# GNN node update on one core: z_in rows of the parked node groups by one-hot products before parking, one ring for all gathers, edge bias on ScalarE

## What was changed

The z_in rows of the 45 groups that will be parked are no longer gathered. z_in (512 x 256) is loaded once into SBUF; for each such group TensorE spreads the 125 in-degrees over the partitions, VectorE compares them with the 512 row numbers, and four products of the one-hots with the table pick the rows, which VectorE adds to `base` ahead of the parking. The side work is planned again: the histogram first, then picks, then the node work in three batches. The other 155 gathers go through one ring of 33 places, whose first 18 do not wait for the scatters to land. ScalarE writes bias times out-degree into PSUM and the W_sum product is accumulated onto it, in place of VectorE's bias addition. The segments have other sizes (the first 25 quads where it had 40), and the first chunk of keys is 100 columns where it was 160.

```diff
-HEAD = 160
+HEAD = 100
...
-SEGMENT_QUADS = (40, 150, 105, 70, 51)
+SEGMENT_QUADS = (25, 160, 105, 75, 51)
...
-PIECE_END = 6
+PIECE_END = 4
...
-GUEST_GATHERS = 18
-GUEST_LEAD = 12
+SPARE_GATHERS = 18
+TABLE_AT = 4
+PICK_AT = 10
...
+LAST_BATCH = 75
...
-BUDGET = 5.5
+BUDGET = 5.3
...
-BASE = (0.8, 1.4, 2.5)
-COST = {"keys": (8.0, 0.0, 0.0), "totals": (0.42, 0.43, 0.0), "starts": (2.0, 0.0, 0.0), "lists": (8.0, 2.0, 0.0),
-        "hist": (0.85, 1.1, 0.0), "stats": (0.62, 0.0, 0.0), "degrees": (2.0, 0.0, 0.0), "indegrees": (0.3, 0.0, 0.0),
-        "clear": (0.0, 0.0, 2.5), "node": (2.3, 0.0, 1.3), "piece2": (0.78, 0.75, 0.0)}
+BASE = (0.7, 1.2, 2.5)
+COST = {"keys": (8.0, 0.0, 0.0), "totals": (0.33, 0.35, 0.0), "starts": (2.0, 0.0, 0.0), "lists": (8.0, 2.0, 0.0),
+        "hist": (0.7, 1.0, 0.0), "stats": (0.62, 0.0, 0.0), "degrees": (2.0, 0.0, 0.0), "indegrees": (0.3, 0.0, 0.0),
+        "clear": (0.0, 0.0, 2.5), "node": (2.3, 0.0, 1.3), "piece2": (0.75, 0.66, 0.0), "pick": (1.1, 3.0, 0.0)}
...
-    batches = ((0, GUESTS), (GUESTS, NW))
+    batches = ((0, ROW_SLOTS), (ROW_SLOTS, LAST_BATCH), (LAST_BATCH, NW))
...
-    put(8, ("lists", 0, 0))
+    put(4, ("lists", 0, 0))
...
-        put(3 * i, ("keys", i, 0))
+        put(3 * i - 1, ("keys", i, 0))
...
-        if left and q >= quad0[s] + 10:
-            for _ in range(min(-(-len(left) // max(1, quad0[s + 1] - 5 - q)), len(left))):
+        if left and q >= quad0[s] + (6 if s == 0 else 10):
+            for _ in range(min(-(-len(left) // max(1, quad0[s + 1] - 4 - q)), len(left))):
...
-        for line in ("node", "hist"):
+        if not todo["hist"] and hist_end == NQ:
+            hist_end = q
+        for line in ("hist", "pick", "node"):
             while q >= KEYS1 and todo[line]:
                 kind, b, part = todo[line][0][1]
-                if kind == "degrees" and NW - len(todo["stats"]) < (GUESTS, NW)[b]:
+                if kind == "pick" and (q < hist_end + PICK_AT or b < GUESTS and NODES - len(todo["node"]) < b + 3):
+                    break
+                if kind == "degrees" and NW - len(todo["stats"]) < batches[b][1]:
...
-                if kind == "node" and part % 2 and b % X_WINDOWS == 0 and b <= GUESTS:
+                if kind == "pick" and b > 0 and b % X_WINDOWS == 0:
...
-    after = [x[1] for kind in ("piece", "hist", "node") for x in todo[kind]]
+    after = [x[1] for kind in ("piece", "hist", "node", "pick") for x in todo[kind]]
...
-    tail_adds = sorted([(4 + w * (ahead + 20) // ROW_SLOTS if w < ROW_SLOTS
-                         else ahead + BACK_LAG + (w - ROW_SLOTS) * (NW - BACK_LAG - 5) // GUESTS, "z_in", w) for w in range(NW)]
-                       + [(ahead + BIAS_LAG + w, "bias", w) for w in range(NW)]
+    tail_adds = sorted([(2 + w * (ahead + Z_LAG) // ROW_SLOTS, "z_in", w) for w in range(ROW_SLOTS)]
                        + [(ahead + ADD_LAG + w, "product", w) for w in range(NW)]
                        + [(ahead + Z_LAG + w, "z_out", w) for w in range(NW)])
     added = {(kind, w): n + 1 for n, (_, kind, w) in enumerate(tail_adds)}
 
-    guests = [("z_in", w) for _, kind, w in tail_adds if kind == "z_in" and w >= ROW_SLOTS]
-    others = [(kind, w) for _, kind, w in tail_adds if kind == "z_out" or kind == "z_in" and w < ROW_SLOTS]
-    step_of = {(kind, w): at for at, kind, w in tail_adds}
-    lead = {g: step_of[g] - ahead if n < GUEST_GATHERS else GUEST_LEAD for n, g in enumerate(guests)}
-    z_order = sorted(guests + others, key=lambda g: (step_of[g] - lead.get(g, 0), g[0] == "z_out"))
-    ring_of = {g: (ring, n, order_) for ring, order_ in enumerate((others, guests)) for n, g in enumerate(order_)}
+    z_order = [(kind, w) for _, kind, w in tail_adds if kind in ("z_in", "z_out")]
+    z_turn = {g: n for n, g in enumerate(z_order)}
+    PLACES = SPARE_GATHERS + GATHERS
...
-        z_places = ([z_rows[:, i, :] for i in range(GATHERS)],
-                    [area_[:, i * D:(i + 1) * D] for area_ in (dst_parts[:, :, :].rearrange("p k t -> p (k t)").bitcast(F32),
-                                                               key_f, gate_normed) for i in range(GUEST_GATHERS // 3)])
+        z_area = dst_parts[:, :, :].rearrange("p k t -> p (k t)").bitcast(F32)
+        z_table = z_area[:, 0:KZ * D].rearrange("p (c d) -> p c d", c=KZ)
+        z_hot = z_area[:, KZ * D:KZ * D + KZ * NODE_P].rearrange("p (c n) -> p c n", c=KZ)
+        assert KZ * (D + NODE_P) <= NTP
...
+        z_places = [area_[:, i * D:(i + 1) * D] for area_ in (z_area, key_f, gate_normed) for i in range(SPARE_GATHERS // 3)] + [
+            z_rows[:, i, :] for i in range(GATHERS)]
         ident = sb("ident", [P, P])
...
-                sp.wait_ge(s_node, (i + 1) * X_WINDOWS)
+                sp.wait_ge(s_pick_added, (i + 1) * X_WINDOWS)
...
+                if q == min(hist_end + TABLE_AT, NQ - 1):
+                    sp.wait_ge(s_in_deg, 1)
+                    sp.dma_start(z_table, z_in.rearrange("(c p) d -> p c d", p=P)).then_inc(s_z_table, 16)
...
-            wait_scattered(pool, NT)
             pool.wait_ge(s_node, NW)
-            for kind, w in z_order:
-                ring, n, order_ = ring_of[kind, w]
-                places, landed = z_places[ring], s_z_row[ring]
+            pool.wait_ge(s_pick_added, GUESTS)
+            pool.wait_ge(s_row_key, NLOAD + 1)
+            for n, (kind, w) in enumerate(z_order):
+                place = n % PLACES
                 table, index = {"z_in": (z_in, deg_i), "z_out": (z_out, out_i)}[kind]
                 if kind == "z_out":
                     pool.wait_ge(s_out_deg, w // COUNTED + 1)
-                if n >= len(places):
-                    pool.wait_ge(s_added, added[order_[n - len(places)]])
-                g.indirect_dma_start(places[n % len(places)][0:NODE_P, :], None, table[:, :],
+                if n >= PLACES:
+                    pool.wait_ge(s_added, added[z_order[n - PLACES]])
+                elif n == SPARE_GATHERS:
+                    wait_scattered(pool, NT)
+                g.indirect_dma_start(z_places[place][0:NODE_P, :], None, table[:, :],
                                      bass.IndirectOffsetOnAxis(index[0:NODE_P, w:w + 1], 0)
-                                     ).then_inc(landed[n % len(places)], 16)
+                                     ).then_inc(s_z_row[place], 16)
...
-                v.tensor_scalar(deg_i[0:LOC, :], ps_in_count, DEG - 1.0, None, ALU.min).then_inc(s_in_deg, 1)
+                v.tensor_scalar(deg_i[0:LOC, :], ps_in_count, DEG - 1.0, None, ALU.min)
+                v.tensor_scalar(deg_h[0:LOC, :], ps_in_count, DEG - 1.0, None, ALU.min).then_inc(s_in_deg, 1)
+
+            def pick(w):
+
+                if w > 0:
+
+                    dve.wait_ge(s_spread, w + 1)
+                    dve.wait_ge(s_node, w)
+                    row = base[0:NODE_P, w - 1, :]
+                    v.tensor_tensor(row, ps_pick, row, ALU.add).then_inc(s_pick_added, 1)
+                if w < GUESTS:
+                    dve.wait_ge(s_spread, w + 1)
+                    v.tensor_tensor(z_hot, ps_spread.unsqueeze(1).to_broadcast([P, KZ, NODE_P]),
+                                    bins[:, :].unsqueeze(2).to_broadcast([P, KZ, NODE_P]), ALU.is_equal).then_inc(s_pick_hot, 1)
...
-                if kind == "bias":
-                    dve.wait_ge(s_summed, piece0[NS - 1] + ahead + w + 1)
-                    last = v.scalar_tensor_tensor(out=row, in0=rows_b[0:NODE_P, 4, :], scalar=acc[0:NODE_P, w, F:SUM], in1=row,
-                                                  op0=ALU.mult, op1=ALU.add)
-                elif kind == "product":
+                if kind == "product":
                     dve.wait_ge(s_y, w + 1)
                     last = v.tensor_tensor(row, ps_y[w % 2][0:NODE_P, 0:D], row, ALU.add)
                 else:
-                    ring, n, _ = ring_of[kind, w]
-                    places = z_places[ring]
-                    dve.wait_ge(s_z_row[ring][n % len(places)], 16 * (n // len(places) + 1))
-                    last = v.tensor_tensor(row, places[n % len(places)][0:NODE_P, :], row, ALU.add)
+                    place = z_turn[kind, w] % PLACES
+                    dve.wait_ge(s_z_row[place], 16 * (z_turn[kind, w] // PLACES + 1))
+                    last = v.tensor_tensor(row, z_places[place][0:NODE_P, :], row, ALU.add)
                 last.then_inc(s_added, 1)
 
             def hot_rows(q):
...
+            dve.wait_ge(s_pick_added, GUESTS)
...
+            def bias(w):
+
+                act.wait_ge(s_summed, piece0[NS - 1] + ahead + w + 1)
+                if w == 0:
+                    act.wait_ge(s_y_bank, 1)
+                elif w >= 2:
+                    act.wait_ge(s_added, added["product", w - 2])
+                a.activation(ps_y[w % 2][0:NODE_P, 0:D], rows_b[0:NODE_P, 4, :], ACT.Identity,
+                             scale=acc[0:NODE_P, w, F:SUM]).then_inc(s_bias, 1)
+
             for w in range(NW):
```

(118 more changed lines are left out.)

## The program it belongs to

```python
in_deg  = minimum(segment_sum(ones, dst), 511)
out_deg = minimum(segment_sum(ones, src), 511)
sum3d   = segment_sum(edge_attr @ W_sum + b_sum, src)
cent_term = sigmoid(centralities @ W_cent + b_cent)      # [12500,1] @ [1,256]
vor_term  = sigmoid(voronoi_values @ W_vor + b_vor)
out = x + h + z_in[in_deg] + z_out[out_deg] + cent_term + vor_term + sum3d
```

## Where the time went without the edit

| what | value |
|---|---|
| time, median of 3 (lowest to highest) | 2478.01 us (2474.7 to 2479.3) |
| profiled execution: its time, its span | 2478.2 us, 2476.4 us |
| GpSimd (POOL) busy | 1861.0 us, 75% |
| VectorE (DVE) busy | 1796.1 us, 73% |
| TensorE (PE) busy | 1702.8 us, 69% |
| ScalarE (ACT) busy | 775.3 us, 31% |
| scatters, GpSimd L498, x1660 | 1606.6 us busy, 530.4 us idle before them |

### One profiled run, no edit

One profiled execution on the slowest core, in us unless ns is written; L12 is line 12 of the kernel. 1 busy time (PEld: TensorE's weight loads), 2 busy tenths in 40 slices (PEclk: granted clock), 3 DMA queues, 4 the chain that ended last, 5 costly groups with the idle time before them and its releaser, 6 DMA issues.

```text
span 2476.4 us, 42540 instructions
## 1 busy us (share of the span) xinstructions
PE 1702.8 (69%) x9095; PEld 1232.6 (50%) x9095; DVE 1796.1 (73%) x6055; ACT 775.3 (31%) x3973; POOL 1861.0 (75%) x1869
## 2 busy tenths in 40 slices
PE   4653876755556766687777766977776876677676
PEld 1212554434333544465555544755555655556565
DVE  6444766777786778787787785876675865677887
ACT  3432332344443244343333342332322333000111
POOL 4777777777777777777777777777777777777886
PEclk6765786665556655798898887998887999798978
DMA  4334874445566444676776766887776977798986
GB/s 133 106 106 121 229 205 129 132 132 147 182 180 183 144 131 124 201 219 203 213 213 200 217 184 179 258 239 216 213 210 187 278 236 218 188 224 204 250 211 174
DMA packets 499627, 465.49 MB, mean 188 GB/s; under 512 B 74023, under 2 KB 459181, under 8 KB 499372
## 3 DMA queue, kind: packets, MB, share of 16 engines
q1 hardware_dynamic: 417326, 313.53, 47.2%
q0 software_dynamic: 78752, 136.44, 17.4%
q10 hardware_dynamic: 3294, 12.80, 1.6%
HBM read 332.60 MB, written 129.73 MB: 187 GB/s over the span
## 4 chain that ended last, share of the span: by engine, by line
POOL 53%; issue 19%; DMA 13%; DVE 6%; PE 5%; ACT 2%; SPq 1%; DVEq 1%; POOLq 0%; ACTq 0%
POOL sorted L498 52%; DMA edge_ring<-in_edge_attr_dram 4%; DMA sorted<-edge_ring,pos_i 4%; DMA edge_ring<-in_L_gnn_z_out_dram,out_i 3%; PE bank L967 2%; DMA piece_ring<-sorted 2%; DVE hot_n L655 1%; ACT junk L848 1%; DVE acc L680 1%; DVE base L772 1%; SPq L393 1%; PE bank L922 1%; POOL edge_ring L515 0%; DVE base L767 0%; POOL dst_parts L515 0%
## 5 line engine op out<-in xcount | busy, mean ns | idle before, releaser
L498 POOL DMA_INDIRECT sorted<-edge_ring,pos_i x1660 | 1606.6, 968 | 530.4 <-issue 490.7
L967 PE MATMUL bank<-piece_ring,hot_n 128*125 128x129 f32 x5320 | 967.1, 332 | 213.0 <-DVE hot_n L655 206.2
L967 PEld LDWEIGHTS bank<-piece_ring,hot_n 128*125 128x125 f32 x5320 | 832.9, 226 | 399.0 <-DVE hot_n L655 350.4
L655 DVE SCALAR_TENSOR_TENSOR hot_n<-bank,wkey,piece_ring 128x250 f32<-128x250 f32 x1330 | 626.5, 471 | 151.3 <-DMA piece_ring<-sorted 124.2
L848 ACT ACTIVATE junk<-bank,mark_col 128x100 bf16<-128x100 f32 x1664 | 548.5, 341 | 253.3 <-PE bank L951 252.5
L680 DVE TENSOR_TENSOR acc<-bank,acc 125x129 f32 x1330 | 378.6, 285 | 56.7 <-PE bank L967 42.6
L855 ACT ACTIVATE edge_ring<-key_f 128x5 f32<-128x5 f32 x332 | 70.5, 212 | 1095.5 <-DMA edge_ring<-in_edge_attr_dram 1093.9
L957 PE MATMUL bank<-hot_w,after_b 128*128 128x400 bf16 x416 | 172.7, 415 | 300.0 <-ACT junk L848 299.4
L848 ACT ACTIVATION_READ_ACCUMULATOR junk<-bank,mark_col 128x1 f32 x1664 | 337.0, 203 | 0.0
L992 PE MATMUL bank<-hot_dl,hot_dh 128*125 128x100 bf16 x1661 | 220.3, 278 | 169.5 <-DVE hot_dh L590 162.2
L786 DVE CAST pos_i<-pos_f 128x4 int32<-128x4 f32 x416 | 79.0, 190 | 334.2 <-ACT junk L848 329.7
(11 more groups left out here) (107 smaller groups left out, 1175.1 us busy)
## 6 DMA issues: line engine op xcount, KB each, us to landing
piece_ring<-sorted SPq DMA_DIRECT2D x1330, 130.0 KB
edge_ring<-in_edge_attr_dram SPq DMA_DIRECT2D x332, 320.0 KB
sorted<-edge_ring,pos_i POOLq DMA_INDIRECT x1660
base<-in_x_dram SPq DMA_DIRECT2D x20, 560.0 KB
out_dram<-base ACTq DMA_DIRECT2D x19, 560.0 KB
out_dram<-base SPq DMA_DIRECT2D x9, 560.0 KB
base<-out_dram SPq DMA_DIRECT2D x9, 560.0 KB
edge_ring<-in_L_gnn_z_out_dram,out_i POOLq DMA_INDIRECT x100, 5.7
```

Source lines behind the costliest of these rows:

```text
L498: g.indirect_dma_start(rows, bass.IndirectOffsetOnAxis(index, 0), edge_ring[:, slot, at, :], None).then_inc(s_scatter[slot], 16)
L655: v.scalar_tensor_tensor(out=hot_n[:, n % HOT_SLOTS, 0:G, :], in0=iota_ps.unsqueeze(1).to_broadcast([P, G, LOC]), scalar=wkey[:, s % 2, c: ...
L967: last = t_.matmul(to, hot_n[:, n % HOT_SLOTS, k, :], piece_ring[:, n % PIECE_SLOTS, k, 0:SUM], start=(k == 0), stop=(k == ROW_GROUPS[s] - 1))
```

## Forecast, written ahead of the run

GpSimd's scatters set the pace until about 2140 us; then a tail of some 335 us with GpSimd gathering nearly without a break and DMA at 98%. Sum: 2478 - 45 - 4 + 3 + 1 = 2433 us, range 2412 to 2458.

## Measured

New time over old: 0.9768, so faster.

The changed kernel takes 2418.79 us (median, 2416.03 to 2423.78), against 2477.22 us for the kernel before on the same chip: a ratio of 0.9768, 95% interval 0.9757 to 0.9778, or 58 us less.

The account below looks back on a forecast made before the run.

Parts of the forecast that it names:

- GpSimd sets the second half of the tail: Tail from about 2250 us: GpSimd issues a gather about every 1.5 us nearly without a break.
- the 98% and 246 GB/s: Tail's second half: DMA share and rate the prediction read beside GpSimd's gathers, with VectorE at 42 of 50 us.
- The price of 1.58 us per gather: Tail: 33 parked-group gathers cost 42.2 us busy and 10.1 us before them, so the 45 cost about 71 us.
- GpSimd and VectorE alone would let the tail shrink by 60 us or more: Tail: about 71 us of GpSimd gathers and VectorE's bias and z_in additions go, allowing 60 us or more.
- The additions' 19 us: Tail: VectorE loses 45 z_in additions for parked groups, about 19 us.
- the bias' 48 us: Tail: VectorE loses 100 bias additions at 478 ns, 48 us.
- DMA moves only 5.8 MB less, 23 us; between the two I take 45 us: Tail: bytes saved give 23 us at 246 GB/s, GpSimd and VectorE 60 or more; 45 us taken between.
- The byte term: Tail: DMA moves only 5.8 MB less, worth 23 us at 246 GB/s.
- The 18 early gathers add a few us: Tail: the 18 early gathers add a few us to the 45 us gain.
- 15 fewer one-hots, 4.4 us; the crowded totals may take that back; picks 3 us: Start: one-hots at 0.29 us save 4.4 us, 160 totals in 15 quads may undo it; main part: picks lose 3 us.
- 1 us of loss that it gives no source for: Last term of the sum, +1 us, not explained in the prediction's text.
- The other side, a scatter stream held up by 60 us: Main part: picks and crowded totals delay TensorE's stream and scatters 60 us or more, leaving 2495 us; slower 0.07.

## Looking back

### Why the prediction was right, and which term was too small

**The main cause.** GpSimd's gathers paced the second half of the tail, from the first z_out gather on: one started every 1.63 us in the mean, 1.28 us of it busy, with gaps of 0.3 us for nearly all. With the 45 gathers for the parked groups left out and nothing else changed, the kernel before went from 2475.99 to 2440.56 us: 35 of the 58 us, most of them in the second half (in the two traces, whose spans differ by 38 us, 26 in the second half, 11 in the first and 2 ahead of the tail). VectorE's part was second: with the 45 additions left out too it took 2433.50 us, 7 less, and in the changed kernel the move of the bias to ScalarE is worth about 7 us (2426.07 us with it put back). The 7 us between 2433.50 and 2426.07 belong to the shorter start, the one ring of 33 places, the order of the additions and the picks together, and were not told apart.

**"GpSimd sets the second half of the tail": right.** The bias move alone, 100 instructions of 478 ns less on VectorE, gave only 11 us while all gathers stood, and VectorE's waits for gathered z_out rows doubled from 20 to 40 us in 150. GpSimd's pace over the same 133 gathers fell from 1.63 to 1.55 us, which is those 11 us. Two readings behind the statement are off: a gather "about every 1.5 us" is 30 in 50 us in the window from 2300 to 2350 us that it rests on, one per 1.67, and the 98% and 246 GB/s are those of the busiest 50 us, where the 150 us around them had 91% and 228 GB/s. The price of 1.58 us per gather, which entered the sum, is read rightly.

**"GpSimd and VectorE alone would let the tail shrink by 60 us or more": right in direction, and 54 us came.** No saving counts in full. GpSimd lost 71 us and the time fell by 35: in the second half VectorE then ran 142 of 150 us, and in the first GpSimd was done early and waited 21 us for out-degrees. The additions' 19 us gave 7, with VectorE waiting more for z_out rows again; the bias' 48 us gave 7 to 11. What each relief ran into is read from the traces' waits.

**"DMA moves only 5.8 MB less, 23 us; between the two I take 45 us": this is the term that was too small.** The tail in the two traces shrank by 53.8 us (336.0 to 282.2 us from the last scatter to the end), 9 more than that. Of the 14 us between the forecast and the measured time these are 9; 4 more lie ahead of the last scatter. The 45 was chosen between 23 and 60 and not worked out, so that it came near is in part luck. The byte term was held to be a brake on the whole tail. With the 45 gathers kept but a sixteenth of their bytes, the kernel took 2471.13 us, 5 us less instead of 23, and all of it before the first z_out gather; the second half took 226.1 us as before. There the 246 GB/s were not all that DMA could give: in the changed kernel 254 GB/s over the same 150 us went through, and 262 in 50 of them. A cost per row, whatever its size, is not ruled out by that run; against it speaks that GpSimd issued on with its 0.3 us gaps. The Trainium skill, "Perfetto Trace Analysis", section "What "DMA-bound" means", tells the case in which the issuing sequencer's track is solid with DMA instructions from the case in which DMA engines bind. The second half of the tail before was nearly of the first kind (120 of 150 us busy, the rest gaps of 0.3 us). The page adds that large descriptors are what matters there, which no run here tests: each gather's rows made 16 times smaller, at the same number of rows, left GpSimd's 1.25 us as it was. Whether the number of gathers counts or the number of rows was not told apart.

**"The 18 early gathers add a few us": wrong, though the sum does not contain them.** With them held back the changed kernel took 2416.51 us, no more than with them. GpSimd waits for the first out-degrees at the end of that half in any case, 16.3 us with the early start and 12.6 us without.

**"15 fewer one-hots, 4.4 us; the crowded totals may take that back; picks 3 us": right in sum.** The first scatter came at 22.3 to 23.5 us in the three traces with the new start and at 27.3 to 27.6 us in the five without. From the first to the last scatter it took 2112.8 to 2115.5 us with the new plan and 2110.3 to 2112.8 us without, some 3 us more in the mean, so about 2 us of gain were left at the last scatter (4 if the changed kernel's own trace is set against that of the kernel before), where the sum, with 1 us of loss that it gives no source for, had none. The picks are 110 us of TensorE (140 were forecast), at 851 to 1261 us, and 49 us of VectorE, which were not forecast; both fit into what these engines had idle, for the scatters kept their pace. Which part of the 3 us is theirs, and which the crowded start's, was not tested; in the window from 23 to 200 us the changed kernel made 136 scatters though it began them 4 us earlier, and the kernel before 135, which speaks for the start.

**The other side, a scatter stream held up by 60 us, did not come:** behind the first scatter GpSimd waited in steps of 0.3 us up to the last, as before, with nothing above that.

### What to carry to other kernels

Look in the tail for the engine whose gaps are nearly all the smallest gap it ever makes; the count of its instructions times their mean length and gap is the most that can be saved. Work moved from there into a stage with another pace can be cheap: 110 us of TensorE and 49 us of VectorE took the place of 71 us of GpSimd, and the stretch from the first to the last scatter grew by 3 us in the mean. Do not take a DMA share near 1.0 and the rate beside it as a floor until the bytes have been changed alone. And do not add the savings of two engines: what one saves is capped by the one behind it, here 35 of 71 us.

### What was not expected of the hardware

A gather of 125 rows takes GpSimd 1.20 us at the least and 0.30 us between two, for rows of 1 KB and of 64 bytes alike; the means of the rows of z_out gathers are 1.21 to 1.32 us, mostly longer in the kernels whose VectorE is busier. The DMA share that the profile shows can pass 1.0 (1.08 at 262 GB/s in the changed kernel), while 1.12 stood beside 233 GB/s in the kernel before's first half of the tail. So the share alone does not tell how near DMA is to its limit.
